# Three attention layers on eight cores: early transfers, engine orders and the DRAM copies of the value-bias rows redone

**Profile.** The page is one execution under the profiler, slowest core; times in us unless marked ns, Lnnn a source line. Parts: engine busy times, 40 slices in busy tenths (PEclk is TensorE's granted clock), DMA queues, the critical chain, the costliest instruction groups (busy, mean ns, idle before and its releaser), DMA issues.

```text
span 158.1 us, 3316 instructions; the slowest of 8 cores (155.7 to 158.1 us)
## 1 busy us (share of the span) xinstructions
PE 151.1 (96%) x1174; PEld 143.3 (91%) x1174; DVE 102.3 (65%) x199; ACT 115.3 (73%) x314; POOL 66.6 (42%) x54
## 2 busy tenths in 40 slices
PE   7979979979999999999999999999999999999993
PEld 6669969859999899999999999999999999999992
DVE  0228588767785466946867773469755656776991
ACT  3369586838898998999984075989989898644440
POOL 1063073499100980087991315880600067021900
PEclk9999999999999999999999999999999999999999
DMA  3596799999796168995048400028400001500001
GB/s 104 116 361 126 214 269 272 301 327 269 176 350 179 34 235 109 345 328 183 11 137 298 156 0 4 0 59 339 139 0 0 6 2 37 228 0 4 0 0 66
DMA packets 8167, 22.88 MB, mean 145 GB/s; under 512 B 976, under 2 KB 2512, under 8 KB 8024
## 3 DMA queue, kind: packets, MB, share of 16 engines
q1 hardware_dynamic: 8008, 22.67, 47.0%
q10 hardware_dynamic: 144, 0.01, 0.1%
HBM read 22.15 MB, written 0.52 MB: 143 GB/s over the span
## 4 chain that ended last, share of the span: by engine, by line
PE 76%; DMA 15%; POOL 4%; ACT 1%; issue 1%; SPq 1%; DVE 0%
PE bank L433 19%; PE bank L586 14%; PE bank L421 11%; DMA raw<-w_all 11%; PE bank L552 9%; PE bank L576 9%; PE bank L563 5%; PE bank L613 5%; DMA bv_less_bias_v_rows<-v 4%; PE bank L621 4%; POOL wv_lo L297 1%; POOL kT L378 1%; POOL wk_lo L297 1%; POOL v L385 1%; ACT wv_hi L649 1%
## 5 line engine op out<-in xcount | busy, mean ns | idle before, releaser
L297 POOL TENSOR_TENSOR wo_lo<-raw,wo_hi 128x1024 fp32r<-128x1024 f32 x6 | 14.8, 2466 | 28.4 <-ACT wo_hi L649 28.4
L703 ACT ACTIVATE prob<-bank,nmax 128x129 f32<-128x129 f32 x64 | 22.7, 376 | 4.8 <-DVE nmax L838 4.5
L297 POOL TENSOR_TENSOR wk_lo<-raw,wk_hi 128x1024 fp32r<-128x1024 f32 (+1 forms) x7 | 14.5, 2065 | 14.7 <-ACT wk_hi L649 14.7
L710 ACT ACTIVATE prob<-prob,rinv 128x128 f32<-128x128 f32 x64 | 20.1, 412 | 0.6 <-DVE rinv L845 0.6
L830 DVE SCALAR_TENSOR_TENSOR qT<-bank,bq_scaled 128x512 f32<-128x512 f32 x16 | 11.0, 691 | 11.1 <-PE bank L433 11.1
L297 POOL TENSOR_TENSOR wv_lo<-raw,wv_hi 128x1024 fp32r<-128x1024 f32 x6 | 14.8, 2473 | 7.6 <-ACT wv_hi L649 7.6
L552 PE MATMUL bank<-kT,qT 128*128 128x129 f32 x128 | 17.0, 276 | 0.6 <-POOL kT L378 0.6
L838 DVE TENSOR_REDUCE nmax<-bank 128x2 f32<-128x258 f32 x32 | 12.9, 423 | 7.0 <-PE bank L552 6.7
L576 PE MATMUL bank<-pT,v 128*128 128x128 f32 x128 | 16.9, 274 | 0.0
L552 PEld LDWEIGHTS bank<-kT,qT 128*128 128x128 f32 x128 | 15.6, 191 | 1.0 <-issue 1.0
L576 PEld LDWEIGHTS bank<-pT,v 128*128 128x128 f32 x128 | 15.8, 191 | 0.3
(11 more groups left out here) (103 smaller groups left out, 376.8 us busy)
## 6 DMA issues: line engine op xcount, KB each, us to landing
raw<-w_all SPq DMA_DIRECT2D x33, 512.0 KB, 6.4
bv_less_bias_v<-bv_less_bias_v_rows SPq DMA_DIRECT2D x8, 256.0 KB, 7.5
v<-fc_in SPq DMA_DIRECT2D x1, 1024.0 KB, 4.7
raw<-w_all SPq DMA_DIRECT2D x2, 256.0 KB, 6.6
bo_rows<-bo_all SPq DMA_DIRECT2D x1, 384.0 KB, 7.7
cin<-ctx_in SPq DMA_DIRECT2D x1, 256.0 KB, 3.5
x<-x_in SPq DMA_DIRECT2D x1, 256.0 KB, 6.9
bv_less_bias_v_rows<-v SPq DMA_DIRECT2D x1, 256.0 KB
```

Of the source, the lines that this page charges most:

```text
L297: eng.tensor_tensor(w_lo, src, w_hi.bitcast(f32), ALU.subtract).then_inc(lo_count((kind, n))[0], 1)
L703: last = act.activation(prob[:, u % 2, h, :], score_ps[half][:, j * TS:(j + 1) * TS], ACT.Exp, bias=nmax[:, u % 2, half, j:j + 1], accum_o ...
L710: last = act.activation(prob[:, u % 2, h, 0:P], prob[:, u % 2, h, 0:P], ACT.Copy, scale=rinv[:, u % 2, h:h + 1])
```

**Timings so far.**

| | before |
|---|---|
| time, median of 3 runs | 159.75 us (159.61 to 160.27) |
| the profiled execution: its time, its span | 159.92 us, 158.1 us |
| spans of the cores | 155.7 to 158.1 us |
| mean granted TensorE clock, by die | 1.000, 0.999 |
| busy: TensorE, ScalarE, VectorE, GpSimd | 151.1, 115.3, 102.3, 66.6 us |
| weight pieces, issue to landing, median | 6.4 us |
| rows read back, issue to landing, median | 7.5 us |
| ScalarE waiting for weight pieces of k, first 50 us | 3.1 us in 3 waits, the longest 1.5 us |

**Computes.**

```python
# layer 0
q = einsum('bcn,dc->bnd', x, Wq) + bq            # d = 16
k = einsum('bcn,dc->bdn', ctx, Wk) + bk[:, None]
v = einsum('bcn,dc->bdn', ctx, Wv) + bv[:, None]
x = einsum('bcm,bnm->bcn', v, softmax(einsum('bnd,bdm->bnm', q, k))) + x
# layers 1 and 2
h = layer_norm(x, scale, offset)
q, k, v = h @ wq + bq, ctx @ wk + bk, ctx @ wv + bv          # 256 -> 16 heads x 128
k, v = concatenate([k, bias_k]), concatenate([v, bias_v])    # one more key per head
x = x + softmax(q @ k / sqrt(128)) @ v @ wo + bo
# feed-forward
x = x + gelu(layer_norm(x) @ w_fc1 + b_fc1) @ w_fc2 + b_fc2
```

**Patch.**

- Context and x go out first on ScalarE's queue instead of SyncE's; a small transfer of 16 columns there (`touch`) is gone. SyncE's list begins with the first-layer weights and the rows.
- The rows are stored in 4 copies instead of 16. The copies lie 18 KB apart (9 rows each, of which 8 are used) instead of 16 KB. When a row is read back, neighbouring partitions now read from different copies, where eight neighbours used to read from the same one.
- GpSimd subtracts the rows first; the two halves of the first weight piece get their low parts on VectorE instead of GpSimd, and some later low parts change sides.
- The orders of all engines change in the part up to about `values 2`; from there on they are the same. Nine fillers instead of six come ahead of the first product, and `l0_keys` now before `context`.
- The empty spaces between some SBUF tiles change.

```diff
-COPIES = 16
+COPIES = 4
-APART = 48
+GS_AT = 80
 "tensor":
-        fill 6, context, l0_keys, fill 4, l0_values, l0_queries 0, l0_queries 1, k 0, l0_scores 0, l0_scores
-        1, k 1, k 2, k 3, l0_transposes 0, l0_transposes 1, k 4, l0_out 0, l0_out 1, k 5, k 6, k 7, norm_out
-        0 0, norm_out 0 1, v 0, v 1, q 0, q 1, v 2, scores 0, q 2, scores 1, q 3, v 3, k 8, scores 2,
-        transposes 0, v 4, values 0, q 4, k 9, q 5, scores 3, transposes 1, v 5, v 6, q 6, q 7, scores 4,
-        transposes 2, values 1, k 10, transposes 3, scores 5, v 7, values 2, outputs 0, outputs 1,
+        fill 9, l0_keys, context, fill 4, l0_queries 0, l0_values, l0_queries 1, k 0, l0_scores 0,
+        l0_scores 1, k 1, k 2, k 3, l0_transposes 0, l0_transposes 1, k 4, l0_out 0, l0_out 1, k 5,
+        k 6, k 7, norm_out 0 0, norm_out 0 1, v 0, v 1, q 0, q 1, v 2, scores 0, q 2, scores 1, q 3,
+        v 3, k 8, scores 2, transposes 0, v 4, scores 3, k 9, q 4, transposes 1, values 0, q 5, v 5,
+        v 6, q 6, scores 4, transposes 2, q 7, k 10, values 1, transposes 3, scores 5, v 7, values
+        2, outputs 0, outputs 1, transposes 4, scores 6, values 3, v 8, v 9, transposes 5, scores 7,
 "scalar":
-        context, l0_keys, split_hi first 0, l0_values, l0_queries 0, l0_queries 1, split_hi first 1, k 0,
-        split_hi k 1, l0_exps 0, k 1, l0_exps 1, split_hi k 2, k 2, l0_transposes 0, split_hi k 3,
-        l0_transposes 1, k 3, k 4, split_hi v 0, k 5, k 6, split_hi q 0, k 7, norm_hi 0 0, norm_hi 0 1,
-        split_hi q 1, split_hi v 1, split_hi k 4, split_hi k 5, exps 0, split_hi v 2, exps 1, norm 0,
+        l0_keys, context, split_hi first 0, l0_queries 0, l0_queries 1, split_hi first 1, l0_values,
+        k 0, split_hi k 1, l0_exps 0, k 1, l0_exps 1, split_hi k 2, k 2, split_hi k 3, l0_transposes
+        0, l0_transposes 1, k 3, k 4, split_hi v 0, k 5, k 6, split_hi q 0, k 7, norm_hi 0 0,
+        norm_hi 0 1, split_hi v 1, split_hi q 1, split_hi k 4, split_hi v 2, exps 0, exps 1,
 ...
 "vector":
-        context, l0_keys, l0_queries 0, l0_queries 1, l0_max 0, l0_max 1, split_lo k 1, l0_norm 0, l0_norm
-        1, split_lo k 2, l0_out 0, stats 0 0, l0_out 1, stats 0 1, xn 0 0, split_lo v 0, xn 0 1, norm_out 0
-        0, norm_out 0 1, v 0, norm_lo 0 0, norm_lo 0 1, v 1, q 0, q 1, split_lo q 1, max 0, v 2, q 2, max 1,
+        l0_keys, context, split_lo first 0, l0_queries 0, l0_queries 1, split_lo first 1, l0_max 0,
+        l0_max 1, split_lo k 1, l0_norm 0, l0_norm 1, split_lo k 2, l0_out 0, l0_out 1, stats 0 0,
+        stats 0 1, xn 0 0, xn 0 1, split_lo v 0, norm_out 0 0, norm_out 0 1, v 0, norm_lo 0 0,
+        norm_lo 0 1, v 1, q 0, q 1, max 0, v 2, max 1, q 2, recip 0, q 3, split_lo k 4, split_lo v
 ...
 "gpsimd":
-        split_lo first 0, rows, split_lo first 1, bq, split_lo k 3, rstd 0 0, rstd 0 1, split_lo q 0,
-        split_lo v 1, key_column 0, key_column 1, key_column 2, split_lo k 5, key_column 3, key_column 4,
-        split_lo k 4, key_column 5, key_column 6, split_lo q 3, split_lo o 0, split_lo k 6, split_lo o 1,
+        rows, split_lo k 3, key_column 0, bq, key_column 1, rstd 0 0, rstd 0 1, split_lo q 0,
+        split_lo v 1, key_column 2, key_column 3, split_lo q 1, key_column 4, key_column 5, split_lo
+        k 5, key_column 6, split_lo v 3, split_lo q 3, split_lo o 0, split_lo o 2, split_lo k 6,
+        split_lo o 1,
 ...
 "sync":
-        ctx, l0w, first, x, rows, load k 0, load k 1, load k 2, prm, store_rows, load k 3, load v 0, load q
-        0, load v 1, row 0, load q 1, load k 4, load k 5, row 1, load v 2, load q 2, load q 3, load v 3, row
-        2, load k 6, load o 0, load v 4, load q 4, row 3, load o 2, load o 3, load v 5, load o 1, load q 5,
+        l0w, rows, first, load k 0, load k 1, store_rows, prm, load k 2, load k 3, load v 0, row 0,
+        load q 0, load v 1, load k 4, load q 1, load v 2, row 1, load k 5, load q 2, load q 3, load
+        v 3, row 2, load k 6, load o 0, load v 4, load q 4, row 3, load o 2, load o 3, load v 5,
+        load o 1, load q 5, row 4, row 5, bo, load o 6, load q 6, load k 7, row 6, load o 4, load v
 ...
         for kind, n in SLOTS.items():
-            if kind == "v":
-                sb("space_before_wv", [P, 2 * APART])
+            if kind == "o":
+                sb("space_before_wo", [P, 96])
 ...
-        bvd_dram = nc.dram_tensor("bv_less_bias_v_rows", (COPIES, SETS, HG * K), f32).ap()
-        touch = sb("touch", [P, 16])
-        sb("space_before_ctxT", [P, 32])
+        sb("space_before_ctxT", [P, 48])
+        bvd_dram = nc.dram_tensor("bv_less_bias_v_rows", (COPIES, SETS + 1, HG * K), f32).ap()[:, 0:SETS, :]
 ...
-                    if step == "ctx":
-                        sp.dma_start(cin[:, :, :], ctx_in.rearrange("b p d -> p b d")).then_inc(in_loaded["ctx"], 16)
-                    if step == "x":
-                        sp.dma_start(x[:, :, :], x_in.rearrange("b p d -> p b d")).then_inc(in_loaded["x"], 16)
 ...
-                        sp.dma_start(bvd[:, n % ROWS, :], bvd_dram[:, n, :].unsqueeze(1).to_broadcast([COPIES, P // COPIES, HG * K])).then_inc(row_loaded[n % ROWS], 16)
+                        sp.dma_start(bvd[:, n % ROWS, :], bvd_dram[:, n, :].unsqueeze(0).to_broadcast([P // COPIES, COPIES, HG * K])).then_inc(row_loaded[n % ROWS], 16)
 ...
-                sp.wait_ge(touched, 16)
 ...
             def _(act):
-                act.dma_start(touch[:, :], w_all[1, 0, :, 0:16]).then_inc(touched, 16)
+                act.dma_start(cin[:, :, :], ctx_in.rearrange("b p d -> p b d")).then_inc(in_loaded["ctx"], 16)
+                act.dma_start(x[:, :, :], x_in.rearrange("b p d -> p b d")).then_inc(in_loaded["x"], 16)
```

More of the change, by code:

```diff
@@ L81 @@
[L81 to L89, removed]
-    "scalar": """
-        context, l0_keys, split_hi first 0, l0_values, l0_queries 0, l0_queries 1, split_hi first 1, k 0,
-        split_hi k 1, l0_exps 0, k 1, l0_exps 1, split_hi k 2, k 2, l0_transposes 0, split_hi k 3,
-        l0_transposes 1, k 3, k 4, split_hi v 0, k 5, k 6, split_hi q 0, k 7, norm_hi 0 0, norm_hi 0 1,
-        split_hi q 1, split_hi v 1, split_hi k 4, split_hi k 5, exps 0, split_hi v 2, exps 1, norm 0,
[L95 to L106, removed]
@@ L107 @@
-    "vector": """
-        context, l0_keys, l0_queries 0, l0_queries 1, l0_max 0, l0_max 1, split_lo k 1, l0_norm 0, l0_norm
-        1, split_lo k 2, l0_out 0, stats 0 0, l0_out 1, stats 0 1, xn 0 0, split_lo v 0, xn 0 1, norm_out 0
-        0, norm_out 0 1, v 0, norm_lo 0 0, norm_lo 0 1, v 1, q 0, q 1, split_lo q 1, max 0, v 2, q 2, max 1,
[L111 to L122, removed]
@@ L123 @@
-    "gpsimd": """
-        split_lo first 0, rows, split_lo first 1, bq, split_lo k 3, rstd 0 0, rstd 0 1, split_lo q 0,
-        split_lo v 1, key_column 0, key_column 1, key_column 2, split_lo k 5, key_column 3, key_column 4,
-        split_lo k 4, key_column 5, key_column 6, split_lo q 3, split_lo o 0, split_lo k 6, split_lo o 1,
[L127 to L130, removed]
@@ L131 @@
-    "sync": """
-        ctx, l0w, first, x, rows, load k 0, load k 1, load k 2, prm, store_rows, load k 3, load v 0, load q
-        0, load v 1, row 0, load q 1, load k 4, load k 5, row 1, load v 2, load q 2, load q 3, load v 3, row
-        2, load k 6, load o 0, load v 4, load q 4, row 3, load o 2, load o 3, load v 5, load o 1, load q 5,
-        row 4, row 5, bo, load o 6, load q 6, load k 7, row 6, load o 4, load v 6, load v 7, load q 7, row
-        7, load o 5, load o 7, load v 9, load v 8, fc1w""",
+        fill 9, l0_keys, context, fill 4, l0_queries 0, l0_values, l0_queries 1, k 0, l0_scores 0,
@@ new lines @@
+        outputs 2, values 4, outputs 3, values 5, transposes 6, k 11, values 6, transposes 7,
+        outputs 4, values 7, outputs 5, outputs 6, v 10, outputs 7, k 12, norm_out 1 0, k 13,
+        norm_out 1 1, v 11, k 14, q 8, q 9, q 10, scores 8, k 15, q 11, scores 9, q 12, transposes
+        8, scores 10, q 13, v 12, transposes 9, scores 11, values 8, q 14, q 15, values 9,
+        transposes 10, scores 12, v 13, values 10, scores 13, transposes 11, outputs 8, values 11,
+        transposes 12, outputs 9, scores 14, v 14, outputs 10, scores 15, values 12, transposes 13,
@@ new lines @@
+        outputs 11, values 13, transposes 14, v 15, outputs 12, values 14, transposes 15, outputs
+        13, values 15, outputs 14, norm_out 2 0, outputs 15, fc1 0 0, fc1 0 1, norm_out 2 1, fc2 0 0
+        0, fc2 0 0 1, fc1 1 0, fc1 1 1, fc2 0 1 0, fc2 0 1 1, fc2 1 0 0, fc2 1 0 1, fc2 1 1 0, fc2 1
+        1 1""",
+    "scalar": """
+        l0_keys, context, split_hi first 0, l0_queries 0, l0_queries 1, split_hi first 1, l0_values,
+        k 0, split_hi k 1, l0_exps 0, k 1, l0_exps 1, split_hi k 2, k 2, split_hi k 3, l0_transposes
+        0, l0_transposes 1, k 3, k 4, split_hi v 0, k 5, k 6, split_hi q 0, k 7, norm_hi 0 0,
+        norm_hi 0 1, split_hi v 1, split_hi q 1, split_hi k 4, split_hi v 2, exps 0, exps 1,
```

(48 more changed lines are left out.)

**Outcome.** The kernel now needs 0.65% less time.

The changed kernel takes 158.88 us (157.88 to 161.13, 12 runs) against 159.79 us before (159.15 to 161.75, 12 runs); the ratio is 0.9935 with a 95% interval of 0.9912 to 0.9958. By the ratio it is 0.65% faster, 1.04 us of 159.79; the medians themselves lie 0.91 us apart. 157.9 us was forecast. Ratios go by executions at full clock; in some executions the cores of one die were granted a lower clock (down to 0.81) and the time was longer.

The account below looks back on a forecast made before the run. The prediction took TensorE to bound the kernel, with gains only in its idle time in the first 36 us. 1.15 + 0.7 + 0.4 - 0.4 = 1.85 us off 159.75 gave 157.9 us, range 156.4 to 159.9.

Parts of the forecast that it names:

- the gain can lie only in the first 36 us: TensorE has no gap from 40 to 120 us, so only its early idle time, 3.0 us, can be won.
- All four waits named: TensorE's early idle: 1.00 us for x, 1.15 before the second first-layer output, 0.22 and 0.62 around v and first scores.
- the wait for x: TensorE idles 1.00 us before the first-layer queries; x issued about 1 us sooner should win 0.7 us.
- the queue passes on to the next loads only behind the store of the rows: Store from 11.78 us takes 6.43 us, next loads wait; store, k 3, v 0, q 0 should issue 4 to 5 us sooner.
- the wait at the second output of the first layer: TensorE's 1.15 us stall there should go, as ScalarE no longer waits for k 3.
- around v and the first scores: Waits of 0.22 and 0.62 us, 0.84 together; half, 0.4 us, won, since transfers stay crowded up to 36 us.
- fillers and shared early bandwidth: Three more fillers ahead of everything, and x, context and weights sharing early bandwidth, cost 0.4 us together.
- from 40 us on the work keeps nearly its order: From 40 to 120 us TensorE has no gap and, apart from the last feed-forward steps, keeps its work and nearly its order.
- the stronger danger: Slower side: 32 partitions per copy bring rows in slowly, 0.84 us stall doubles, first weights 1 us late: 160.8; slower 0.17.
- the forecast sum of 1.85 us: Total expected gain: 1.15 second output, 0.7 wait for x, 0.4 around v and scores, less 0.4 fillers and bandwidth.

**Why the prediction was right, and where steps of it were wrong.**

The main cause: with context and x issued on ScalarE's queue, and with the bias rows subtracted and stored sooner and in a quarter of the bytes, the transfers that TensorE waits for come sooner, and it reaches the first attention scores of layer 1 2.1 us sooner (median of eight cores; 3.1 us between the slowest cores, 35.01 to 31.90). 0.9 us of that is there at the first k projection, the rest comes behind it. Of the 3.1 us the slowest core gives back 1.8 us, because ScalarE's new order asks for a weight piece of wo that lands last; with that one piece asked for later the kernel took 157.25 us instead of 158.71. What is left on the slowest core is 1.3 us at the first output projection and 1.04 us in the measured time: 158.88 us against 159.79 in medians of 12 runs each, ratio 0.9935 (0.9912 to 0.9958), with 157.9 us forecast. (1.04 us is 0.65% of 159.79, by the ratio.)

- **That the gain can lie only in the first 36 us, in TensorE's waits: right.** All four waits named (1.00, 1.15, 0.22 and 0.62 us) are gone, and from the first output projection to the feed-forward every core takes 78.0 us before and 78.0 to 78.2 after. The loss between 32 and 62 us was not foreseen (below).
- **That the wait for x would give 0.7 us: right.** The first k projection starts at 9.61 instead of 10.49 us (medians of the cores), 0.9 us sooner. With context and x back on SyncE's queue, TensorE waited 1.1 to 3.0 us for x again and started that projection 1.9 us later (11.45 against 9.51 us) than with the second queue on the same chip.
- **That the queue passes on to the next loads only behind the store of the rows, 6.43 us, and that this would come 4 to 5 us sooner: wrong in the reading, right in the size.** Before, the next weight load was issued at 12.13 us, directly behind the store's own issue at 11.78; only the first row and the loads behind it waited until the store had landed at 18.21. What had held the queue, for 5.8 us on the slowest core, was the subtraction on GpSimd. The store now goes out at 5.8 to 7.6 us instead of 10.7 to 12.0.
- **That the wait at the second output of the first layer would go, 1.15 us: right.** The lead grows from 0.9 to 1.9 us there. It needs the early subtraction: with the low parts of the first weight piece put back ahead of and around the subtraction on GpSimd, the store went out at 11.2 to 12.4 instead of 5.8 to 7.2 us, first scores came 3.9 us later and the kernel took 162.6 us, 3.9 us more. That overstates the step, because the new list of SyncE also has piece 2 of wk behind the store, where the old one had it ahead.
- **That 0.4 us would be gained around v and the first scores: right in the median, too small for the slowest core.** The lead grows by another 0.2 us in the median, but by 1.3 us between the slowest cores of the two profiles, because the cores that waited there before were those that ended last.
- **That fillers and shared early bandwidth would cost 0.4 us: not seen.** Context lands 5.1 us after its issue instead of 3.5 (slowest cores), and TensorE still waits for it behind nine fillers on three cores (0.85 us on the slowest), yet the first k projection comes sooner on the median core and on the slowest.
- **That from 40 us on the work keeps nearly its order and so nothing happens there: this step failed.** ScalarE's order in this stretch was changed as well: it takes piece 2 of wo ahead of three pieces that have landed. It waits 0.3 to 3.4 us for it, and four of eight cores lose 0.4 to 1.8 us between first scores and first outputs, where before all took 29.2 to 29.5 us. With that one step moved behind the three pieces (and its low part on GpSimd one place back) the kernel took 157.25 us beside 158.71 us for the changed kernel on the same chip, ratio to before 0.9817 (0.9753 to 0.9881), and every core took 29.2 to 29.3 us. The landing itself did not move: that piece landed at a median of 51.1 us before and 51.4 us after. A pause of the transfers from 31 to 38.6 us, caused by a low part moved to VectorE, is not the cause: with the pause left in and only ScalarE's order mended, no core lost anything. With the pause shortened by 4 us instead, ScalarE's wait was gone too, but on a chip with a low clock; what that is worth in time is open.
- **That the stronger danger was the rows, 32 partitions reading each copy: it did not come, but the forecast gave the spacing of the copies no term at all.** With four copies 18 KB apart the later rows land in 5.5 to 6.7 us (median of each core's; 5.1 to 7.2 in a second profile), where the old copies took 6.8 to 8.1. With the same four copies 16 KB apart the kernel took 162.24 us, ratio to before 1.0108 (1.0032 to 1.0184): slower than the kernel before, and 2.9 us worse than with 18 KB. First scores came no later (31.6 us); the loss came behind them, part of it a halved clock on three cores. With everything about the rows as before (16 copies, 16 KB apart, eight neighbours on one copy), the new orders took 163.48 us: 1.3 us were lost before the first scores, with the load behind the store taking 3.5 us to issue, and the rest behind them. The 160.8 us that the forecast gave for this danger is not the sum of its own terms: 0.84 and 1 us on top of 159.75 make 161.6.

So the forecast sum of 1.85 us is close to what the median core gained up to the first scores (2.1), and the measured time falls short of it by what was given back later. The parts of the change don't add up one by one: taken away alone, the spacing is worth 2.9 us, the early subtraction 3.9, the rows as a whole 4.8, each more than the 1.04 us that the change gains. Each of these three also holds a part in which TensorE's clock halved behind a wait of 2.4 to 3.3 us on some cores. The new orders lean on early and fast rows, and lose more without them than the old orders did. At a spacing of 16 KB, 4 copies in the new reading order reach the first scores 1.4 us sooner than 16 in the old (31.6 against 33.0 us); in time (ratios 1.0108 and 1.0202, whose intervals overlap) the difference is not clear. The number of copies and their reading order were not separated, nor were the new spaces between SBUF tiles and the moved low parts tested by themselves.

**What to carry to other kernels.**

When transfers come sooner, check at every consumer that it asks for pieces in the order in which they land: one weight piece too early in ScalarE's list gave back 1.46 us of this change, more than the 1.04 us that the change gained. Read the same step on all cores, not on the slowest alone, because a loss that hits only some of them sets the time. When many partitions read a few copies from DRAM, measure the spacing of the copies by itself. When a part of a change is taken away to price it, look at the clock as well: a wait of 3 us cost the slow cores up to 3.1 us more than its length.

**What the runs showed of the hardware.**

- **Four copies 16 KB apart are read back more slowly than 18 KB apart.** Row 3 took 9.0 to 11.8 us to land against 6.9 to 9.4, with the DMA engines busy 1.00 instead of 0.89 and moving 199 instead of 269 GB/s on the same core, 44 to 54 us (199 to 232 instead of 240 to 273 over all cores). The two were measured on two chips, on which the kernel before took 160.3 and 160.1 us. It did not show before 32 us: first scores came at 31.6 us with 16 KB and 31.7 with 18. The Trainium skill (DMA: Bandwidth & Descriptors, Latency and other measured facts) tells of a rate that falls at row pitches of 2 MiB and more and comes back with 4 KiB of padding, and infers that streams meet on the same HBM channels. Here 2 KB of padding on a spacing of 16 KB made the difference; the mechanism was not shown by these runs.
- **A transfer issued behind a large store is slow to issue.** Behind 16 copies (256 KB) the next weight load took 3.5 us to issue, behind 4 copies (64 KB) 0.7, with one small transfer between in both. In the kernel before (256 KB) the second load behind the store took 3.2 us.
- **A wait of TensorE can cost more than its length.** At a clock of 1.00 throughout, cores that were idle for 0.1 to 2.8 us between first scores and first outputs lost another 0.5 to 0.7 us (29.3 us being what the work takes without a wait). Where the granted clock fell to 0.50, behind waits of 2.37, 2.70, 2.91, 3.03 and 3.09 us, they lost another 1.5 to 3.1 us. Waits of 2.68 and 2.76 us on two other cores left it at 1.00, so the length of the wait alone did not decide.
